# Softmax values of two output rows from one weight load, fp8 transposes, and a finer, moved order of steps in a four-layer image kernel

### What does this kernel compute?

```python
# layer 0: group norm, 7x7 window attention with scores from a 7x7 convolution
qk = concat([q * scale, k])                       # q, k, v = 1x1 convolutions of _gn(x)
attn = conv(qk, w_dm, 7x7) + b_dm + bias_table    # 3 heads x 49 taps per pixel
attn = softmax(attn, over the 49 taps)
out  = sum over taps of v_pad[shifted by tap] * attn
x = x + w_proj @ out + b_proj
# layer 1: 3x3 depthwise convolution with weights computed from the pooled image
x = x + _L1_conv_ref(_gn(x), ...)
# layer 2: tokens; 96 -> 192, relu, FFT over the 3136 tokens, relu per frequency, inverse FFT, 192 -> 96
t = t + _L2_attn_ref(_ln_t(t), ...)
t = t + _L2_ffn_ref(_ln_t(t), ...)   # 96 -> 384 -> 96, inputs rounded to fp8 (e5m2), sums to fp16
# layer 3: linear attention (no softmax), 6 heads, then the same fp8 feed-forward form
t = t + _L3_attn_ref(_ln_t(t), ...)
t = t + _L3_ffn_ref(_ln_t(t), ...)
```

### What was edited?

The values matmuls take each pair of value rows once per unit and head instead of once for each of the two outputs: a weight load now serves both outputs where both need it, with a 224-column matmul read from two strided slices of the band; 15 matmuls per unit take the place of 24, with the same number of streamed columns (the order of taps in the band is changed to suit). The transposes ahead of the two feed-forward layers take fp8 input, written by ScalarE in place of f32, as plain fp8 matmuls with an fp8 identity. The matmul to the hidden width of the Fourier layer takes 128 token rows as weights and streams 192 columns, instead of 64 and 96, and the rows go to HBM as 192 adjacent values instead of 96. Slots are cut to half the size and steps are given new places, among them evictions and casts later than the step that feeds them. The scores come back in three parts (15, 9 and 6 frequencies) instead of two (15 and 15), and 12 slots of half a unit, instead of 2 of one unit, lie between the last part and the next stage. The third group of frequencies has 9 and the fourth 3. Ring banks can be fixed: scores alternate between two, the late projections use the third; the others take the bank used least recently.

```diff
--- before.py
+++ after.py
@@ -56,7 +56,7 @@
 WCHUNK = 3
 CHUNKS = NF // WCHUNK
 WSIZE = 2 * WCHUNK * WIN * 2 * TAPS
-FGROUPS = ((0, 9), (9, 18), (18, 24), (24, 30))
+FGROUPS = ((0, 9), (9, 18), (18, 27), (27, 30))
@@ -110,10 +110,10 @@


 COST = dict(scores=2.6, tap=3.7, gn1_stats=4.0, gn0_stats=4.0, image=2.5, xtr=3.0, gram=2.5, next_image=2.5)
-UNIT, LAG = 4, 12
-
-
-def pipeline(*steps, each=1.0):
+UNIT, LAG = 8, 24
 def image_slots():
...
     yield from pipeline(
         (0, 1, "scores", range(NF)), (3, 3, "scores_out", range(CHUNKS)), (4, 3, "scores_store", range(CHUNKS)),
-        (9, 1, "project", range(6, 9)), (10, 1, "project_high", range(6, 9)), (11, 1, "project_low", range(6, 9)),
-        (18, 1, "project", range(9, 12)), (19, 1, "project_high", range(9, 12)), (20, 1, "project_low", range(9, 12)),
-        (19, 1, "scores_return", [0]), (33, 1, "scores_return", [1]), (35, 1, "rest", [0]))
-    each = 2.0
+        (9, 3, "project", range(6, 12)), (10, 3, "project_high", range(6, 12)), (11, 3, "project_low", range(6, 12)),
+        (19, 1, "scores_return", [0]), (27, 1, "scores_return", [1]), (33, 1, "scores_return", [2]), (45, 1, "rest", [0]))
     yield from pipeline(
-        (0, UNIT, "row_idft", range(UNITS)), (1, UNIT, "shift", range(UNITS)), (2, UNIT, "exp", range(UNITS)),
-        (3, UNIT, "sums", range(UNITS)), (4, UNIT, "divide", range(UNITS)), (5, UNIT, "probs_store", range(UNITS)),
-        (8, UNIT, "band_load", range(UNITS)), (LAG, UNIT, "values", range(UNITS)),
+        (0, UNIT, "row_idft", range(UNITS)), (1, UNIT, "shift", range(UNITS)), (3, UNIT, "exp", range(UNITS)),
+        (4, UNIT, "sums", range(UNITS)), (6, UNIT, "divide", range(UNITS)), (8, UNIT, "probs_store", range(UNITS)),
+        (15, UNIT, "band_load", range(UNITS)), (LAG, UNIT, "values", range(UNITS)),
         (LAG + 1, UNIT, "values_out", range(UNITS)),
-        (LAG + UNIT + 2, 2 * UNIT, "proj", range(7)), (LAG + UNIT + 3, 2 * UNIT, "proj_out", range(7)),
-        *next_image_slots(4), each=each)
+        (LAG + UNIT + 3, 2 * UNIT, "proj", range(7)), (LAG + UNIT + 4, 2 * UNIT, "proj_out", range(7)),
+        *next_image_slots(4), each=1.0)

...
@@ -209,10 +211,12 @@
                   proj="d")
     for _, slot in image_slots():
         for step, i in slot:
-            if step in engine:
+            if step == "project" and i >= 6:
+                yield engine[step], step, i, 2
+            elif step in engine:
                 yield engine[step], step, i
             elif step == "scores" and i % WCHUNK == 0:
-                yield "a", step, i // WCHUNK
+                yield "a", step, i // WCHUNK, i // WCHUNK % 2


 def first_jobs():
@@ -274,14 +278,17 @@


     def __init__(self, banks, jobs):
-        self.banks, self.places, self.order, counts = banks, {}, [], {"a": 0, "d": 0}
-        for engine, stage, i in jobs:
+        self.banks, self.places, self.order, counts, last = banks, {}, [], {"a": 0, "d": 0}, [None] * len(banks)
+        for engine, stage, i, *fixed in jobs:
             counts[engine] += 1
-            self.places[stage, i] = len(self.order)
-            self.order.append((engine, counts[engine]))
+            at = len(self.order)
+            bank = fixed[0] if fixed else min(range(len(banks)), key=lambda n: -1 if last[n] is None else last[n])
+            self.places[stage, i] = at
+            self.order.append((engine, counts[engine], bank, last[bank]))
+            last[bank] = at

     def bank(self, stage, i):
-        return self.banks[self.places[stage, i] % len(self.banks)]
+        return self.banks[self.order[self.places[stage, i]][2]]

     def engine(self, stage, i):

@@ -345,7 +357,7 @@
                    for b in range(2)] for low in range(2))
         BAND0 = X0 + 58 * 64
         BAND_FLAT = [area(BAND0 + i * BROW, 128, BROW) for i in range(2)]
-        BAND = [band.rearrange("p (x e j q) -> p j q e x", x=W, e=2, j=NEAR) for band in BAND_FLAT]
+        BAND = [band.rearrange("p (x e n) -> p n e x", x=W, e=2) for band in BAND_FLAT]
         EX = [area(BAND0 + 2 * BROW + i * TAPS * QCOLS, 2 * W, TAPS * QCOLS)
               .rearrange("p (t q) -> p t q", q=QCOLS) for i in range(2)]
         WF_FLAT = [area(BAND0 + i * WSIZE // 2, 128, WSIZE // 2).bitcast(F16) for i in range(2)]
@@ -383,7 +395,7 @@
         XA3 = area(Y0, 128, XH * C1).rearrange("p (i c) -> p i c", c=C1)
         Y = area(Y0, 96, N)
         F0 = Y0 + N
-        XF8 = [area(F0 + i * 384, 128, 384).rearrange("p (i c) -> p i c", c=96) for i in range(2)]
+        XF8 = [area(F0 + i * 96, 128, 96).bitcast(F8).rearrange("p (i c) -> p i c", c=96) for i in range(2)]
         XQ = [area(F0 + 768 + i * 128, 96, 128).bitcast(F8) for i in range(2)]
         HQ = [area(F0 + 1024 + i * 384, 128, 384).bitcast(F8).rearrange("p (m t) -> p m t", m=3) for i in range(2)]
         gram = area(F0 + 1024, C1, C1)
@@ -585,8 +598,8 @@
                     if part == 0:
                         eng.wait_ge(c_full["a"], image.past("row_dft", 6))
                     for i in range(2):
-                        eng.wait_ge(scores_out[i], 16 * ((3 - i) if part == 0 else 5))
-                    f0, f1 = (0, NF // 2) if part == 0 else (NF // 2, NF)
+                        eng.wait_ge(scores_out[i], 16 * (3 - i, 4, 5)[part])
+                    f0, f1 = ((0, 15), (15, 24), (24, NF))[part]
                     for e in range(2):
                         for ri in range(2):
                             p = TURN * e + NF * ri
@@ -641,11 +654,11 @@
                 def row_store(g):
                     eng.wait_ge(f_emptied["a"], head.past("dft_y", 2 * g))
                     eng.wait_ge(f_emptied["d"], head.past("dft_y", 2 * g + 1))
-                    for half in range(2):
+                    for xh in range(2):
                         for ri in range(2):
-                            p = 64 * half + KP * ri
-                            eng.dma_start(scratch[8 * g:8 * g + 8, ri, :, half].rearrange("x k c -> k x c"),
-                                          AY[g % 2][p:p + KP].rearrange("k s (x c) -> k (s x) c", c=96)
+                            p, x0 = 64 * xh + KP * ri, XH * xh + 4 * g
+                            eng.dma_start(scratch[x0:x0 + 4, ri].rearrange("x k h c -> k x (h c)"),
+                                          AY[g % 2][p:p + KP].rearrange("k s (x n) -> k (s x) n", n=192)
                                           ).then_inc(rows_out[g % 2], 16)

                 def column_load(part):
@@ -882,7 +895,7 @@

                 def row_idft(u):
                     if u == 0:
-                        eng.wait_ge(scores_in, 128)
+                        eng.wait_ge(scores_in, 192)
                     bank = room(image, c_emptied, "row_idft", u)
                     eng.matmul(bank[0:2 * W, 0:6 * TAPS], par("row_idft"), ST[:, :, :, PB * u:PB * u + PB],
                                start=True, stop=True).then_inc(c_full["d"], 1)
@@ -890,13 +903,15 @@
                 def values(u):
                     bank = room(image, c_emptied, "values", u)
                     eng.wait_ge(band_in[u % 2], 16 * (u // 2 + 1))
-                    for i in range(PB):
-                        pairs = [j for j in range(NEAR) if 1 <= PB * u + i + j <= 29]
-                        for j in pairs:
-                            for h in range(HEADS):
-                                mm = eng.matmul(bank[32 * h:32 * h + 32, 112 * i:112 * i + 112],
-                                                VT[:, PB * u + i + j - 1, 32 * h:32 * h + 32], BAND[u % 2][:, j, 2 * h + i],
-                                                start=(j == pairs[0]), stop=(j == pairs[-1]))
+                    near = [w for w in (1, 2, 3, 0, 4) if 1 <= PB * u + w <= 29]
+                    for w in near:
+                        i, n = max(0, w - 3), min(PB - 1, w) - max(0, w - 3) + 1
+                        for h in range(HEADS):
+                            at = QCOLS * (NEAR - 1 - w + i) + PB * h + i
+                            mm = eng.matmul(bank[32 * h:32 * h + 32, 112 * i:112 * (i + n)],
+                                            VT[:, PB * u + w - 1, 32 * h:32 * h + 32],
+                                            BAND[u % 2][:, at:at + (n - 1) * (QCOLS + 1) + 1:QCOLS + 1],
+                                            start=(w == near[0]), stop=(w == near[-1]))
                     mm.then_inc(c_full["a"], 1)

                 def proj(c):
@@ -950,15 +965,13 @@

                 def hidden(g):
                     eng.wait_ge(f_emptied["a"], head.past("xt2", g))
-                    for xh in range(2):
-                        bank = room(head, f_emptied, "hidden", 2 * g + xh)
-                        for i in range(4):
-                            at = 128 * i + 64 * xh
-                            for half in range(2):
-                                mm = eng.matmul(bank[64 * half:64 * half + 64, 96 * i:96 * i + 96],
```

(100 more changed lines are left out.)

3 lines of the change are left out of this document (added).

### What does the profiler show before the change?

The page is one execution under the profiler, slowest core; times in us unless marked ns, Lnnn a source line. Parts: engine busy times, 40 slices in busy tenths (PEclk is TensorE's granted clock), DMA queues, the critical chain, the costliest instruction groups (busy, mean ns, idle before and its releaser), DMA issues. The chain is left out here.

```text
span 3231.1 us, 58103 instructions
## 1 busy us (share of the span) xinstructions
PE 2339.4 (72%) x21612; PEld 1795.2 (56%) x21612; DVE 1657.0 (51%) x4565; ACT 1459.3 (45%) x3111; POOL 975.4 (30%) x1511
## 2 busy tenths in 40 slices
PE   5464576687778786876778786977787777846756
PEld 1053465565656565765656664755665565624634
DVE  7711252557265644637265734656364725564643
ACT  6521113335454354625354454625462545536754
POOL 0000101117231443217221633236221723165243
PEclk9997779798889797878889798978888888967855
DMA  2346636852575257542575257534665166511200
GB/s 102 131 119 146 188 107 155 210 177 63 127 185 163 70 142 149 146 140 78 121 186 170 66 138 164 159 104 119 126 173 175 49 141 166 166 44 30 78 1 16
DMA packets 347429, 402.97 MB, mean 125 GB/s; under 512 B 299614, under 2 KB 312172, under 8 KB 317756
## 3 DMA queue, kind: packets, MB, share of 16 engines
q1 hardware_dynamic: 347132, 399.01, 46.6%
HBM read 323.42 MB, written 75.50 MB: 123 GB/s over the span
## 5 line engine op out<-in xcount | busy, mean ns | idle before, releaser
L897 PE MATMUL bank<-arena 128*32 128x112 f32 x5280 | 363.2, 371 | 183.9 <-DMA arena<-bands 183.9
L877 PE MATMUL bank<-arena 128*98 128x168 f16 x5040 | 446.0, 249 | 61.9 <-issue 46.2
L877 PEld LDWEIGHTS bank<-arena 128*98 128x98 f16 x5040 | 423.1, 132 | 92.7 <-issue 69.3
L776 POOL CAST arena<-arena 128x512 fp8e5<-128x512 f16 x336 | 290.9, 871 | 528.6 <-DVE arena L1655 528.6
L897 PEld LDWEIGHTS bank<-arena 128*32 128x32 f32 x5280 | 276.2, 134 | 275.9 <-issue 235.1
L1209 ACT ACTIVATE arena<-arena,second_ln_shift,second_ln_scale 128x96 f32<-128x96 f32 x672 | 257.2, 456 | 49.2 <-POOL second_ln_shift L764 49.2
L737 POOL TENSOR_TENSOR arena<-arena,inv 112x294 f32<-112x294 f32 x112 | 87.9, 785 | 601.8 <-DVE inv L1522 601.8
L1565 DVE SCALAR_TENSOR_TENSOR arena<-arena,taps 96x3136 f32<-96x3136 f32 x72 | 250.7, 3482 | 0.2
L1168 ACT ACTIVATE arena<-bank 96x224 f32<-96x224 f32 x112 | 39.4, 352 | 463.7 <-PE bank L897 463.7
L1288 ACT ACTIVATE arena<-bank 128x512 f16<-128x512 f32 x336 | 195.5, 592 | 49.1 <-PE bank L1037 48.3
L1037 PE MATMUL bank<-arena,ff_w1q 96*128 96x512 fp8e5 x336 | 147.0, 451 | 82.3 <-ACT arena L1280 37.7
(11 more groups left out here) (196 smaller groups left out, 4845.5 us busy)
## 6 DMA issues: line engine op xcount, KB each, us to landing
arena<-bands SPq DMA_DIRECT2D x112, 1344.0 KB, 6.1
arena<-taps_hat SPq DMA_DIRECT2D x80, 1029.0 KB, 6.9
scratch<-arena SPq DMA_DIRECT2D x224, 96.0 KB, 2.1
arena<-x_in SPq DMA_DIRECT2D x17, 1176.0 KB, 11.0
scores_hat<-arena SPq DMA_DIRECT2D x80, 192.9 KB
arena<-scores_hat SPq DMA_DIRECT2D x64, 241.2 KB, 9.8
arena<-dft_x_in SPq DMA_DIRECT2D x56, 196.0 KB, 4.0
arena<-idft_x_in SPq DMA_DIRECT2D x56, 196.0 KB, 2.6
```

Source lines behind the costliest of these rows:

```text
L776: eng.tensor_copy(HQ[q % 2][:, m, :], Z16[j % 2], saturate=False).then_inc(up_done, 1)
L877: mm = eng.matmul(bank[0:2 * TAPS, 168 * i:168 * i + 168], WF[n % 2][:, low, i, ky, :], q[g % 2][:, at, :, ky:ky + H], start=(ky == 0 and ...
L897: mm = eng.matmul(bank[32 * h:32 * h + 32, 112 * i:112 * i + 112], VT[:, PB * u + i + j - 1, 32 * h:32 * h + 32], BAND[u % 2][:, j, 2 * h ...
```

### How long did it take before?

| | before |
|---|---|
| runs, median | 3235.63 us (3219.32 to 3241.39, 3 runs) |
| profiled execution, own time | 3233.18 us |
| its span | 3231.1 us |
| mean granted TensorE clock | 0.839 |
| TensorE matmul busy | 2339.4 us (72%) |
| TensorE weight load busy | 1795.2 us (56%) |
| VectorE / ScalarE / GpSimd busy | 1657.0 / 1459.3 / 975.4 us |
| DMA | 347,429 packets, 402.97 MB |

### Did it help?

Run time went up by 2.8%.

The kernel after takes 3324.1 us (median of 4 runs, 3317.71 to 3336.91) beside 3238.5 us for the kernel before: a ratio of 1.028 (95% interval 1.024 to 1.033; the two medians alone give 1.026), slower, where about 3.7% faster was forecast. The profiled execution spans 3319.4 us.

A forecast was written before the change was run, and what follows sets the result against it. TensorE, busy 72% of the span, was taken to bound most of each round, the rest being waits for data. Of 255 to 280 us saved, 120 counted: 3236 - 120 = 3116; predicted 3115 us, range 3040 to 3190.

The forecast's parts named there:

- a little under half: Whole kernel: of the 255 to 280 us of TensorE's time saved, 120 us was counted as coming through.
- chains that the change only re-times: Outside the values stage: VectorE, ScalarE and GpSimd hand on in chains the change only re-times; no separate size given.
- Values: Values matmuls: 15 for 24 a unit cuts 3.3 us to 1.9 or 2.1, over 112 units 130 to 155 us less.
- the 234 ns for 112 columns of three heads: Values matmuls: 2.1 ns a column, from a 384-column matmul's 801 ns; the rest of 412 ns is weight loads and issue.
- faster values would run into the waits for the bands: Values stage: already waits 183.9 us for the bands, with DMA at 0.68 late on; faster values meet the same loads.
- Transposes: 448 transposes taking 84.5 us: in fp8 an estimated third, 55 us less.
- Hidden matmuls: Hidden matmuls: the same columns streamed in half the instructions, about 10 us less.
- Return of the scores: TensorE's 98.3 us wait for the scores: smaller last part and longer distance take off 60 us or more.
- The way to the other side: One order: moved steps and fixed banks add some 30 us a round over eight rounds, about 3270 us; slower chance 0.06.

### Why was the prediction wrong?

The kernel merges three lists of steps into one order: layer 0, the second stream (layer 1 and the Fourier layer) and the third (feed-forward layers and linear attention). The prediction counted 255 to 280 us of TensorE time off, let a little under half through, and gave 3115 us; it took the new places of the steps for a mere re-timing. Measured were 3324 us against 3238.

**The main cause is the new order of the second stream's steps.** With the lists of the second and third stream put back and all else of the change kept, the kernel took 3174 us, 1.7% less than before, which lies inside the predicted 3040 to 3190. With only the third put back, so that the second stream's list is the one difference to that, it took 3346 us: 172 us for that list, 19 us in each round of all three streams. Two parts of it, each taken alone into the 3174 us kernel, gave 3229 us (from the tokens to the row store) and 3315 us (the Fourier transforms along x), 1.5 and 4.2 points of the list's 5.5, a point being one per cent of the time before.

**The step that failed: "chains that the change only re-times".** The list moved to slots of half the size, and the description of the change has its evictions "placed one or two half slots later"; converted to one unit, most are nearer: an eviction that stood one whole slot behind its matmul now stands one half slot behind it. And matmuls moved ahead of the work that used to cover their wait. The mix matmuls (the products with the second weight matrix, one group of frequencies at a time) had stood behind the next group's DFT matmuls in TensorE's order; now they stand ahead of them, and TensorE stops for VectorE's relus: 41 us of waits with the Fourier part alone moved, 1.9 us without. The DFT along y had stood between the transposes of the next tokens and the transposes ahead of the hidden matmuls; now it stands ahead of both, and TensorE stops at the latter for ScalarE's normalization: 75.8 us with the part from tokens to row store alone moved, 12.3 us without. At the DFT itself hardly any wait arose.

**More than half of the loss is TensorE busy longer at a lower clock.** Over the 3174 us kernel, the second list adds 100 us to TensorE's busy time for the same instructions (2307 to 2407 us, mean granted clock 0.851 to 0.817) and 73 us to its idle time. The Fourier part alone adds 79 and 67, the part from tokens to row store 37 and 4. In the round that has no layer 0, the Fourier part took 60 us at a granted clock of 0.91 with the old places and 89 us at 0.69 with the new, for the same matmuls of the Fourier part: TensorE stood longer at the lower of its two levels (1.2 and 2.4 GHz). The sixteen records of one group's mix took 3.30 us there instead of 1.72. The Trainium skill, TensorE: Matmul & The Clock Gate, section "What's actually happening", says that the throttled state is the default and activity releases it. The trace agrees as far as the two go together over the whole stretches, 0.91 with TensorE busy 83% of the time and 0.69 with 76%; but in the first 20 us TensorE was busy 17.6 us at 0.53 with the new places and 16.3 us at 0.81 with the old, since slower instructions fill more of the time. That the waits caused the lower clock is likely, not shown: no run fixes the clock.

**Evictions close behind their matmul are part of it too.** With only these moved up in the second list, and the order of its matmuls kept, the kernel took 3261 us, 2.4 points over the 3174 us kernel; there TensorE's idle time grew by 68 us and its busy time by 17. But moving the evictions of the kernel after one half slot back made it slower, not faster (3428 us), as their consumers had stayed near. The two together suggest that what counts is the whole way from matmul through eviction to the next matmul. How the 5.5 points divide stays open: no run moved the matmuls alone, and every new list, that of the close evictions too, also falls otherwise between the steps of the other streams. What this shift alone costs was not measured.

**Values (130 to 155 us forecast): 2 us.** 15 matmuls for 24 left the group at 361.1 us instead of 363.2, while its weight loads fell from 276.2 to 175.4 us of busy time: these had been hidden. The failed term is the 234 ns for 112 columns of three heads, taken from a matmul that streams adjacent columns. The bands are read 48 values apart; both kernels need about 410 ns per 112 columns and three heads (363.2 / 880 and 361.1 / 880). With as many adjacent columns it is 257.8 / 880 = 293 ns; what the other 59 ns over the 234 are, no run shows. That faster values would run into the waits for the bands was right in kind: with the adjacent columns 103 us less of TensorE's time made the kernel about 27 us shorter (3297 us, measured once).

**Transposes (55 us forecast): 31 to 32 us**, 84.5 to 52.5 in the kernel after and 53.3 with the new instructions alone; the third to which fp8 was to bring them had no row behind it. **Hidden matmuls (10 us forecast): none**, 97.5 to 97.2 us with the new instructions alone, though their records fell not to half, as the prediction had it, but to a quarter (1792 to 448), each streaming twice the columns. In all, the new instructions in the old order took 25 us off TensorE's busy time and gave 3215 us, 0.4% less than before.

**Return of the scores (60 us or more forecast): 44 us of waits**, 98.3 to 54.1, so right in kind and too large. With it, the layer-0 list as a whole is worth 1.3 points, though its scores matmuls now wait longer for their taps and for the late projections (15.7 to 72.4 and 0 to 44.8 us in the kernel after). What in it makes the gain was not taken apart.

**The way to the other side** was named in kind, new waits in the one order at 30 us a round over eight rounds, and held at a chance of 0.06. Its size was near: the second stream's list costs 172 us over eight rounds, 21 to 22 us each. What it was set against was missing, as the instructions alone gave 14 us and with the layer-0 list 55. Its sum doesn't come out either: 3236 - 255 + 240 and the 130 to 155 us of grown band waits make about 3350 to 3375, not 3270.

### What carries over to other kernels?

When a schedule's grid is refined, convert every distance to the old unit, and list for each in-order engine which instruction moved ahead of which: here two consumers put in front of the independent work that had covered their waits cost those waits, and a lower clock came with them. Move matmul, eviction and next matmul together, and judge each stream's list by itself: here a good list for layer 0 (1.3 points) and a bad one for the second stream (5.5 points) came in one change. Rewriting a list on a finer grid also shifts it against the other streams, so a control that changes only the grid belongs among the runs. And what a part costs is to be read against the same kernel without that part: in the six full rounds the whole change cost 20 us, where the bad list alone cost 113. Before counting on fewer weight loads, compare the time per streamed column with that of a matmul whose columns are adjacent.

### What did the runs show of the hardware?

The stride of a matmul's streamed operand has a price. The f32 values matmuls, three heads on 32 columns each, took 361 us with columns 192 bytes apart and 258 us with adjacent ones, for the same number of columns. Cutting their weight loads from 24 to 15 a unit, at the wide stride, left them at 361 for 363 us.
